# TensorE's batches written out instead of looped, blocks aligned behind the output projection, the last norm's sums and attention's set-up moved

## The chip, the cores and the metric

The kernel runs on one core of a Trainium2 chip. The metric is the time of one execution in device microseconds (us). The profile comes from one execution of the kernel that the hardware profiler recorded. In it, PE is TensorE's matmul, PEld its weight load (which can lie under a matmul), DVE is VectorE, ACT ScalarE, POOL GpSimd and SP SyncE; PEq, DVEq and so on are the engines' sequencers, which hand instructions to them.

## What is computed

The input `x` is (8, 512, 128): eight sequences ("batches") of 512 rows. Cut to what matters:

```python
xn  = layernorm(x)
out = x + global_attention(xn) + stack(xn)
# global_attention: 16 heads of 8, softmax over all 512 rows, projection Wo, bias bo
# stack: DEPTH = 6 layers, each
x = attn_layer(shift_tokens(x), Wqkv, q_scale, k_scale, Wo) + x
#   q, k l2-normed, scaled, rotated; 16 heads of 64; each window of 32 rows
#   looks at itself and the window before it
x = ffn_layer(shift_tokens(x), ln_g, ln_b, W1, b1, W2, b2) + x
#   layer norm, 128 -> 2*341, a * gelu(gate), 341 -> 128
```

Everything is fp32 at the matmuls of the stack.

## The kernel before

The program has four parts, each a block that all engines enter and leave together (a barrier between two parts).

1. `layer_norm_and_transpose` (L101) loads `x` into `res`, norms it, and turns it on TensorE into `xT` (channels by rows), which the stack works on in place. Its last DVE operation adds the attention's output bias `bo` to all of `res` (L177). Its SyncE queue also issues the loads of the stack's first weights and of the window mask. ScalarE casts the mask (L188) as its last work.
2. `global_attention` (L295) adds attention's result to `res`, in units over a pipeline of PE, DVE, ACT and POOL, with orders written out in the same manner as the stack's. It begins with the loads of its own weights (L367 to L370) and POOL's memsets of `at_stack` and `at_vs` (L390 to L397), and ends with the store of `res` to a DRAM buffer `kept`, on which SyncE waits before it leaves the block.
3. `windowed_stack` (L645) runs the six layers: 6 x 8 = 48 units, one for each batch of each layer. Each unit goes through the same stages: per 128-row tile the projections `q`, `k`, `v` (L1103), norm and rotation on ACT, DVE and POOL, transposes `qT`, `kT` (L1052), scores `s` (L1060, L1071), softmax, transposes `r`, products `va` and `vb` (L1086); then once per unit the output projection `wo` (L1126), `centre` (L1130), `var` (L1133), the FFN `h` (L1139) and `y` (L1144).
4. `add_up` (L1149): once the stack is done, `kept` has been fetched back over the weights' buffer; for each batch PE turns `xT` back (L1164), DVE adds it to the fetched rows (L1173), SyncE stores the sum.

The stack is software pipelined. Each engine has an order written out by hand (`PE_ORDER`, `DVE_ORDER`, ...): one pass over it is a step, and a stage marked `-` belongs to the unit before, `--` to the one before that. Step 0 runs only what unit 0 needs, and so on; step 48 and 49 run what is left of units 46 and 47. PE's step reads `... s0 wo- r0 qT1 kT1 vb0 va0 k3 centre- s1 var- v1`, then again from `kT2- q3- ...`. In PSUM four slots of two banks are shared by the stages, so a stage waits for the reader of what lay in its slot before; semaphores carry these waits and those for data.

How the steps become instructions differs by engine. On PE, steps 0 to 3 are written out, and then a hardware loop runs 11 times over four more steps:

```python
for first in range(RUN):                      # RUN = 4, L750
    step(first, 0, None, first, False)
eng.addr_align(FETCH)                         # L753, FETCH = 256
with eng.Fori(1, DEPTH * BATCH // RUN) as i:  # L754
    for s in range(RUN):
        if s:
            eng.addr_align(FETCH)             # L757
        step(RUN * i + s, ...)
```

The functions that the diff touches, and what calls them:

Of the kernel before, what the change touches and what calls it, by code (L numbers as in the profile page):

```python
# [100 lines left out]
def layer_norm_and_transpose(nc, io, res, xT, ident, early):  # L101

    with ExitStack() as ctx:
# [7 lines left out]
        bo = sb("ln_bo", [P, D])  # L111
# [10 lines left out]
        def _(sp):  # L122
# [4 lines left out]
            sp.dma_start(bo[:, :], io["bo_rows"]).then_inc(loaded, 16)  # L127
# [12 lines left out]
        def _(pool):  # L140
# [9 lines left out]
            pool.wait_ge(loaded, 32)  # L150
            nc.gpsimd.tensor_tensor(early.centring[:, :], ident[:, :], early.ones[:, :], ALU.subtract).then_inc(cleared, 1)
            pool.wait_ge(cleared, 12)
            for v in (early.va, early.vb):
                pool.memset(v[:, :, :, DH:VA], 1.0).then_inc(ready, 1)

        @block.vector
        def _(dve):
# [13 lines left out]
            for i in range(TILES):  # L171
# [3 lines left out]
            dve.wait_ge(xn_done, TILES)  # L175
            dve.wait_ge(loaded, 32)
# [4 lines left out]
        def _(act):  # L181
            act.wait_ge(agg_done, TILES + 1)
# [4 lines left out]
            act.wait_ge(early.S["mask_loaded"], 16)  # L187
            nc.scalar.copy(early.mask[:, :, :], mask32[:, :, :]).then_inc(early.S["const_ready"], 1)  # L188
            act.wait_ge(loaded, 32)
            for r in range(2):  # L190
                rows = slice(DH * r, DH * r + DH)
                nc.scalar.copy(early.unit16[rows, :], ident[rows, DH * r:DH * r + WIN]).then_inc(
                    early.S["const_ready"], 1)

        @block.tensor
        def _(pe):
            pe.wait_ge(loaded, 32)
# [97 lines left out]
def global_attention(nc, io, res, xT, ident, early):  # L295
# [6 lines left out]
    with ExitStack() as ctx:  # L302
        sb = lambda n, s, d=F32: ctx.enter_context(nc.sbuf_tensor(n, s, d))
        sem = lambda n: ctx.enter_context(nc.semaphore(n))
        w_qkv = sb("at_wqkv", [P, 3 * P])
        w_o = sb("at_wo", [P, P])
        bias = sb("at_bias", [P, 2 * P])
        bias_v = sb("at_bias_v", [P, 4, HD])
# [5 lines left out]
        stack = sb("at_stack", [P, 2, CH, SLOTS], BF16)  # L314
# [3 lines left out]
        vs = [sb(f"at_vs{i}", [P, HPT, 4, 32]) for i in range(DEEP)]  # L318
# [12 lines left out]
            "loaded", "cleared", "ident_done", "parts_link", "shift_link", "outputs_link", "shift_rows",  # L331
            "passed", "kept"]}
# [33 lines left out]
        def _(sp):  # L366
            sp.dma_start(w_qkv[:, :], io["at_wqkvT"]).then_inc(S["loaded"], 16)  # L367
            sp.dma_start(w_o[:, :], io["at_woT"]).then_inc(S["loaded"], 16)
            sp.dma_start(bias[:, :], io["at_bias"]).then_inc(S["loaded"], 16)
            sp.dma_start(bias_v[:, :, :].rearrange("p b d -> p (b d)"), io["at_bias_v"]).then_inc(S["loaded"], 16)  # L370

# [10 lines left out]
            for first, end in ((0, 24), (24, TILES)):  # L382
                wait(sp, "y_read", end - 1)
                sp.dma_start(kept[:, first:end, :], res[:, first:end, :]).then_inc(S["kept"], 16)
            sp.wait_ge(S["kept"], 32)

        @block.gpsimd
        def _(pool):
            credit(pool, S, AT_EVENTS, "pool")
            pool.memset(stack[:, :, :, :], 0.0).then_inc(S["cleared"], 1)  # L390
            for v in vs:
                pool.memset(v[:, :, :, :], 0.0).then_inc(S["cleared"], 1)
            pool.wait_ge(S["cleared"], 1 + DEEP)

            pool.memset(stack[:, 1, :, SHIFT_ROW:SHIFT_ROW + 3], -1.0).then_inc(S["cleared"], 1)
            for v in vs:
                pool.memset(v[:, :, :, HD:HD + 1], 1.0).then_inc(S["cleared"], 1)  # L397
            pool.wait_ge(S["cleared"], 2 + 2 * DEEP)
# [861 lines left out]
```

## Time and profile before

| what | value |
| --- | --- |
| time, median of 3 runs | 3597.51 us (3596.64 to 3598.01) |
| time of the profiled execution | 3596.61 us |
| its span (first to last recorded instruction) | 3594.8 us |
| PE busy | 3418.6 us, 95% of the span |
| DVE busy | 3173.1 us, 88% |
| ACT busy | 2346.6 us, 65% |
| POOL busy | 1507.8 us, 42% |

The program is one long pipeline, so the span splits along time: 28 us of layer norm, some 440 us of attention, some 3,100 us of the stack (48 steps of about 63 us), some 11 us of the last sums and their stores. A busy share near 100% over a stage says that this engine sets its pace; a gap before an instruction names in brackets what ended it.

### The profile page before, as it was taken

To read this page: it belongs to the slowest core of one execution; us is meant where nothing else is said; L and a number is where in the kernel's file an instruction comes from. 1 tells how busy PE (TensorE), PEld (TensorE's weight loads), DVE (VectorE), ACT (ScalarE), POOL (GpSimd) and SP (SyncE) were. 2 spreads that over 40 slices of the span, in tenths; PEclk is the share of its full clock that TensorE was granted. 3 is DMA by queue.
4 is the path that set the end of the run, shared out by engine and by line. 5 is a ranking of instruction groups with operands and counts; after the bars stand their busy time and mean duration, and the time that the engine had idled before them with its cause. 6 is when DMAs were issued, how large, how long until landed. Compare 5 with 4: busy or idle time off the path is not lost. (4 is left out here: it accounts for less than half of the span.)

```text
span 3594.8 us, 150765 instructions
## 1 busy us (share of the span) xinstructions
PE 3418.6 (95%) x64800; PEld 1945.6 (54%) x64800; DVE 3173.1 (88%) x3696; ACT 2346.6 (65%) x3217; POOL 1507.8 (42%) x924
## 2 busy tenths in 40 slices
PE   5999969999999999999999999999999999999997
PEld 2333335555555555555555555555555555555554
DVE  6999958889899898899889899898998989999894
ACT  3888746665766667666676666767666676666764
POOL 3333234344444444444444444444444434444441
PEclk7999979999999999999999999999999999999999
DMA  2000011111111111111111111111111111111112
GB/s 73 2 1 1 1 44 38 32 42 31 35 52 37 42 31 43 36 48 39 31 47 32 36 51 32 47 31 37 52 37 39 31 47 32 47 39 32 47 31 68
DMA packets 59837, 132.38 MB, mean 37 GB/s; under 512 B 10420, under 2 KB 33464, under 8 KB 59320
## 3 DMA queue, kind: packets, MB, share of 16 engines
q1 hardware_dynamic: 59320, 124.04, 11.9%
q8 instruction: 501, 8.21, 0.9%
q14 instruction: 16, 0.13, 0.0%
HBM read 23.58 MB, written 4.19 MB: 8 GB/s over the span
## 5 line engine op out<-in xcount | busy, mean ns | idle before, releaser
L1103 PE MATMUL slot<-w_qkv,xs 128*128 (+1 forms) x2304 | 1096.9, 606 | 34.4 <-ACT xs L955 30.5
L832 POOL TENSOR_TENSOR cosq<-cosq,sinq 128x1024 f32<-128x1024 f32 x384 | 904.7, 2368 | 442.1 <-DVE sinq L872 436.3
L827 POOL TENSOR_TENSOR half_sq<-sq 128x1024 f32<-128x1024 f32 x192 | 453.9, 2364 | 1302.3 <-ACT sq L963 1290.4
L1103 PEld LDWEIGHTS slot<-w_qkv,xs 128*128 128x128 f32 x2304 | 405.3, 191 | 410.8 <-issue 397.2
L870 DVE TENSOR_TENSOR cosq<-slot,table 128x1024 f32<-128x1024 f32 x384 | 468.5, 1220 | 67.2 <-ACT sq L963 60.7
L963 ACT ACTIVATE sq<-slot 128x1024 f32<-128x1024 f32 x384 | 393.5, 1025 | 193.9 <-PE slot L1103 193.7
L872 DVE TENSOR_TENSOR sinq<-slot,table 128x1024 f32<-128x1024 f32 x384 | 466.5, 1215 | 0.0
L898 DVE TENSOR_TENSOR qk<-cosq,ry 128x1024 f32<-128x1024 f32 x384 | 459.4, 1218 | 1.3 <-POOL cosq L832 1.3
L1052 PE MATMUL slot<-ident,qk 128*128 128x128 f32 x3072 | 399.4, 276 | 33.4 <-issue 16.3
L1052 PEld LDWEIGHTS slot<-ident,qk 128*128 128x128 f32 x3072 | 350.1, 142 | 149.4 <-issue 82.3
L1126 PE MATMUL slot<-oT,w_o 128*128 128x512 f32 x768 | 342.4, 599 | 2.4 <-DVE oT L923 2.4
L997 ACT COPY probT<-slot 128x1024 f32<-128x1024 f32 x192 | 194.2, 1012 | 221.7 <-PE slot L1052 221.7
L467 DVE TENSOR_REDUCE at_rowmax<-at_slot 128x2 f32<-128x1024 f32 x256 | 304.2, 1221 | 14.0 <-PE at_slot L562 13.6
L991 ACT ACTIVATE prob<-prob 128x1024 f32<-128x1024 f32 x192 | 203.5, 1060 | 168.6 <-DVE prob L907 167.4
L518 ACT ACTIVATE at_probs<-at_slot 128x1024 f32<-128x1024 f32 x256 | 256.0, 1028 | 72.5 <-PE at_slot L575 71.5
L1071 PE MATMUL slot<-kT,qT 64*32 64x64 f32 x24576 | 281.9, 225 | 6.3 <-issue 6.1
L1071 PEld LDWEIGHTS slot<-kT,qT 64*32 64x32 f32 x24576 | 278.2, 105 | 17.1 <-issue 7.4
L906 DVE TENSOR_REDUCE smax<-slot 128x16 f32<-128x1024 f32 x192 | 234.6, 1222 | 55.6 <-PE slot L1071 55.6
L916 DVE TENSOR_TENSOR o<-slot,rden 128x512 f32<-128x512 f32 x384 | 265.6, 692 | 13.2
L1139 PE MATMUL slot<-xs,w 128*114 128x512 f32 x576 | 272.1, 595 | 3.0 <-ACT xs L1031 3.0
L975 ACT COPY va<-slot 128x1024 f32<-128x1024 f32 x192 | 193.8, 1009 | 106.6 <-PE slot L1086 78.3
L980 ACT COPY qT<-slot 128x1024 f32<-128x1024 f32 x192 | 194.6, 1014 | 86.5 <-PE slot L1052 86.5
(120 smaller groups left out, 4684.0 us busy)
## 6 DMA issues: line engine op xcount, KB each, us to landing
vb<-va SPq DMA_DIRECT2D x192, 390.0 KB, 3.5
vb<-va SPq DMA_DIRECT2D x144, 130.0 KB, 3.7
w_qkv<-in_w_qkv SPq DMA_DIRECT2D x56, 192.0 KB, 3.0
w_o<-in_w_o SPq DMA_DIRECT2D x6, 512.0 KB, 5.0
w<-in_w SPq DMA_DIRECT2D x6, 342.0 KB, 5.0
res<-in_x SPq DMA_DIRECT2D x4, 512.0 KB, 6.1
out<-w_qkv SPq DMA_DIRECT2D x8, 256.0 KB, 3.1
kept<-res SPq DMA_DIRECT2D x1, 1536.0 KB, 8.4
```

Of the source, the lines that this page charges most:

```text
L467: nc.vector.reduce_max(rowmax[:, :, n], slot("max", n)[:, :, :], AX.X).then_inc(S["max_read"], 1)
L827: nc.gpsimd.tensor_tensor(half_sq[:, :, :], squares[:, :, 0, :], squares[:, :, 1, :], ALU.add).then_inc(S["folded"], 1)
L832: nc.gpsimd.tensor_tensor(cosq[:, side], cosq[:, side], sinq[:, side], ALU.add).then_inc(S["qk"[side] + "_added"], 1)
L870: nc.vector.tensor_tensor(cosq[:, side].rearrange("p h a d -> p h (a d)"), ps.rearrange("p h a d -> p h (a d)"), cos[:, None, :].broadcast ...
L872: nc.vector.tensor_tensor(sinq[:, side], ps[:, :, ::-1, :], sin.rearrange("p (a d) -> p a d", a=2)[:, None, :, :].broadcast_to([P, HEADS, ...
L898: nc.vector.tensor_tensor(qk[:, side], cosq[:, side].rearrange("p h a d -> p h (a d)"), ry[:, side * HEADS:(side + 1) * HEADS, None].broad ...
L963: nc.scalar.activation(sq[:, "qk".index(name)].rearrange("p h d -> p (h d)"), flat(name, n), ACT.Square).then_inc(S[name + "_squared"], 1)
L1052: last = nc.tensor.transpose(flat(kind, n)[:, c * P:(c + 1) * P], src[:, c * P:(c + 1) * P], ident[:, :])
L1071: last = nc.tensor.matmul(slot("s", t)[32 * g:32 * g + 32, r, (4 * a + n) * DH:(4 * a + n + 1) * DH], qT[rows, c, tok:tok + WIN], kT[t % 2 ...
L1103: last = nc.tensor.matmul(slot(kind, n)[:, i, :], xs[:, n * P:(n + 1) * P], w_qkv[:, unit // BATCH % 2, "qkv".index(kind), i * SEQ:(i + 1) ...
L1126: last = nc.tensor.matmul(slot("wo")[:, 0, :], w_o[:, c, :], oT[:, :, a, :, r, half, :], start=c == 0, stop=c == QCH - 1)
L1139: last = nc.tensor.matmul(slot("h", n)[0:JW, a, :], w_1[:, a, n, :], z[:, :], start=True, stop=True)
```

## The change

Three parts, in one diff.

**TensorE's steps.** All 48 steps are written out; there is no loop, and the waits' values are constants. There is one `addr_align(256)` ahead of step 0, and behind every `wo` an `addr_align(256, offset=160)`, which fills with NOPs until the next instruction is the 160th of a block (counted from 0). `passed(pe)` behind the waits of `s`, `va` and `vb` is gone.

**The last norm's sums.** The fourth part and its barrier are gone. In the last unit's steps PE turns back batches 0 to 3 ahead of `centre` and 4 to 6 ahead of `var`; DVE adds their sums behind the last `residual`, ahead of `z`; SyncE stores each. Batch 7 follows at the end.

**Attention's set-up.** Attention's four loads are issued in the first part, ahead of the mask's; so are POOL's memsets. The addition of `bo` to `res` moves behind unit 0's bias additions in attention, and each `y` addition waits for it. ScalarE's mask work stands ahead of its square root. The wait for the store to `kept` moves out of attention: SyncE waits for it ahead of the fetch, DVE ahead of each unit's first `turn`, whose output `oT` now lies first in the stack's memory, where `res` lay.

```diff
 class Ahead:   # new: at_wqkv, at_wo, at_bias, at_bias_v, at_bo, at_stack, at_vs, two semaphores
...
 layer_norm_and_transpose, sync:
             sp.dma_start(ident[:, :], io["ident"]).then_inc(loaded, 16)
-            sp.dma_start(bo[:, :], io["bo_rows"]).then_inc(loaded, 16)
+            sp.dma_start(ahead.w_qkv[:, :], io["at_wqkvT"]).then_inc(ahead.loaded, 16)
+            sp.dma_start(ahead.w_o[:, :], io["at_woT"]).then_inc(ahead.loaded, 16)
+            sp.dma_start(ahead.bias[:, :], io["at_bias"]).then_inc(ahead.loaded, 16)
+            sp.dma_start(ahead.bias_v[:, :, :].rearrange("p b d -> p (b d)"), io["at_bias_v"]).then_inc(ahead.loaded, 16)
+            sp.dma_start(ahead.bo[:, :], io["bo_rows"]).then_inc(ahead.loaded, 16)
 vector (last operation of the part):
-            nc.vector.tensor_tensor(res[:, :, :], res[:, :, :],
-                                    bo[:, None, :].broadcast_to([P, TILES, D]), ALU.add).then_inc(xn_done, 1)
 scalar (the lines with - come from behind the copies of xT):
+            act.wait_ge(early.S["mask_loaded"], 16)
+            nc.scalar.copy(early.mask[:, :, :], mask32[:, :, :]).then_inc(early.S["const_ready"], 1)
...
             act.wait_ge(agg_done, TILES + 1)
             nc.scalar.activation(std[:, :], std[:, :], ACT.Sqrt).then_inc(std_done, 1)
 global_attention, sync:
-                sp.dma_start(kept[:, first:end, :], res[:, first:end, :]).then_inc(S["kept"], 16)
-            sp.wait_ge(S["kept"], 32)
+                sp.dma_start(kept[:, first:end, :], res[:, first:end, :]).then_inc(early.S["kept"], 16)
 vector:
+                    if isinstance(g, int) and g == 0:
+                        nc.vector.tensor_tensor(res[:, :, :], res[:, :, :],
+                                                ahead.bo[:, None, :].broadcast_to([P, TILES, D]),
+                                                ALU.add).then_inc(S["bo_added"], 1)
 windowed_stack, units:
             if order is PE_ORDER:
-                for first in range(RUN):
-                    step(first, 0, None, first, False)
-
                 eng.addr_align(FETCH)
-                with eng.Fori(1, DEPTH * BATCH // RUN) as i:
-                    for s in range(RUN):
-                        if s:
-                            eng.addr_align(FETCH)
-                        step(RUN * i + s, (RUN * i + s) // BATCH, None, RUN + s, True)
+                for first in range(DEPTH * BATCH):
+                    step(first, first // BATCH, None, first, False)
 tensor:
+            def turn_back(first, end):
+
+                wait(pe, "y_read", LAST + end - BATCH)
+                for b in range(first, end):
+                    if b >= 4:
+                        pe.wait_ge(S["summed"], b - 3)
+                    for t in range(TPB):
+                        last = nc.tensor.transpose(sum_bank(b)[:, t * P:(t + 1) * P], xT[:, b, t * P:(t + 1) * P], ident[:, :])
+                    last.then_inc(S["sum_filled"], 1)
...
+                if ends and (kind, n) == ("centre", 0):
+                    for name in ("va", "vb"):
+                        wait(pe, name + "_read", LAST, TPB - 1)
+                    turn_back(0, 4)
+                if ends and (kind, n) == ("var", 0):
+                    turn_back(4, BATCH - 1)
+                if ends and (kind, n) == ("h", 0):
+                    pe.wait_ge(S["summed"], BATCH - 1)
...
-                    passed(pe)
...
                 last.then_inc(S[kind + "_filled"], 1)
+                if kind == "wo":
+                    pe.addr_align(FETCH, offset=BLOCK_AT)
             units(pe, PE_ORDER, stage)
+            turn_back(BATCH - 1, BATCH)
 vector:
+                    if isinstance(unit, int) and unit == LAST:
+                        add_sums(0, BATCH - 1)
```

How this moves instructions on PE shows at three places. The first is a step's first projection, ahead of the probabilities' transposes (names: `xs` the unit's shifted rows, `va` and `prob` of the unit before). Before, inside the loop:

```order
L1086 MATMUL slot<-va,probT 32x65 x16
L723 ISA [waits ws_xs_ready,ws_v_read]
L1103 ISA [waits ws_w_qkv]
L1103 MATMUL slot<-w_qkv,xs 128x512
L1103 ISA
L1103 MATMUL slot<-w_qkv,xs 128x512
L1052 MATMUL slot<-ident,prob 128x128 [waits ws_probs,ws_va_read]
```

The same place in a step of the changed kernel:

```order
L1115 MATMUL slot<-va,probT 32x65 x16
L1151 MATMUL slot<-w_qkv,xs 128x512 [waits ws_w_qkv,ws_v_read,ws_xs_ready]
L1151 MATMUL slot<-w_qkv,xs 128x512
L1081 MATMUL slot<-ident,prob 128x128 [waits ws_probs,ws_va_read]
L1081 MATMUL slot<-ident,prob 128x128 x7
```

The register instructions are gone, and the waits sit with the matmul. The second place is around the output projection (names: `oT` the turned attention output of the unit before, `kT`, `qT`, `prob`, `qk` those of the new unit). Before, inside the loop:

```order
L1071 MATMUL slot<-kT,qT 32x64 x64
L723 REGISTER_ALU [waits ws_k_read]
L1126 MATMUL slot<-oT,w_o 128x512 [waits ws_w_o,ws_turned]
L1126 MATMUL slot<-oT,w_o 128x512 x7
L1052 MATMUL slot<-ident,prob 128x128 [waits ws_probs,ws_s_read]
L1052 MATMUL slot<-ident,prob 128x128 x7
```

In the changed kernel:

```order
L1100 MATMUL slot<-kT,qT 32x64 x64
L1172 MATMUL slot<-oT,w_o 128x512 [waits ws_k_read,ws_w_o,ws_turned]
L1172 MATMUL slot<-oT,w_o 128x512 x7
L1193 ISA
L1081 MATMUL slot<-ident,prob 128x128 [waits ws_probs,ws_s_read]
L1081 MATMUL slot<-ident,prob 128x128 x7
```

`L1193 ISA` stands for the NOPs of `addr_align`: between the output projection and the transposes behind it there are now fillers, in every step. The third place is PE's end of the stack. Before, behind the last unit's `va`:

```order
L1126 MATMUL slot<-oT,w_o 128x512 [waits ws_vb_read,ws_w_o,ws_turned]
L1126 MATMUL slot<-oT,w_o 128x512 x7
L1130 MATMUL slot<-xs,centring 128x512 [waits ws_xs2_ready,ws_vb_read]
L1133 MATMUL slot<-sqc,ones 128x512 [waits ws_centered_sq]
L1139 MATMUL slot<-xs,w 114x512 [waits ws_qT_read,ws_w_1,ws_z_ready]
```

In the changed kernel:

```order
L1172 MATMUL slot<-oT,w_o 128x512 [waits ws_vb_read,ws_w_o,ws_turned]
L1172 MATMUL slot<-oT,w_o 128x512 x7
L1193 ISA
L1129 MATMUL slot<-ident,xT 128x128 [waits ws_y_read,ws_vb_read,ws_va_read]
L1129 MATMUL slot<-ident,xT 128x128 x15
L1176 MATMUL slot<-xs,centring 128x512 [waits ws_xs2_ready,ws_vb_read]
L1129 MATMUL slot<-ident,xT 128x128 [waits ws_summed,ws_y_read]
L1129 MATMUL slot<-ident,xT 128x128 x3
```

The fillers and sixteen transposes (four batches turned back) stand between the last output projection and its `centre`, twelve more behind it.

## Rows read from the trace of the kernel before

**Rows 1.** The page: busy time of PE, and granted clock in 40 slices.

```profile
PE 3418.6 (95%) x64800; PEld 1945.6 (54%) x64800; DVE 3173.1 (88%) x3696; ACT 2346.6 (65%) x3217; POOL 1507.8 (42%) x924
...
PEclk7999979999999999999999999999999999999999
```

**Rows 2.** Windows: stretch, length; PE, PEld, DVE, ACT, POOL busy; clock, DMA share, GB/s.

```profile
578.93:641.38 62.45, 62.18 (x1240) 37.25 (x1238) 57.26 (x63) 41.76 (x59) 28.19 (x12) 1.00 0.13 38
641.38:709.62 68.24, 64.65 (x1239) 38.13 (x1238) 57.45 (x63) 42.22 (x60) 28.19 (x12) 0.97 0.12 35
709.62:777.58 67.96, 63.85 (x1240) 38.33 (x1239) 57.35 (x63) 41.42 (x57) 28.21 (x12) 0.97 0.12 35
777.58:840.59 63.01, 62.20 (x1240) 37.25 (x1238) 57.30 (x63) 41.64 (x59) 28.16 (x12) 1.00 0.13 37
1222.03:1286.60 64.57, 62.39 (x1239) 37.21 (x1238) 57.28 (x63) 41.90 (x59) 28.20 (x12) 1.00 0.13 37
777.58:3509.22 2731.64, 2678.43 (x53235) 1600.58 (x53234) 2470.64 (x2697) 1794.97 (x2495) 1211.94 (x516) 1.00 0.14 39
```

**Rows 3.** Timeline, PE at a looped step's first projection: start, duration, idle before and releaser.

```profile
1371.91 1.55 PE L1103 MATMUL slot<-w_qkv,xs 128*128 x3 [0.57 <-ACT xs L955]
```

**Rows 4.** Lines and timeline, PE, the fillers at L753 and what follows them.

```profile
L753 PEldq NOP  x81: 13/13/13, 712.0 to 718.0; - x81
...
718.36 0.90 PE L1052 MATMUL slot<-ident,qk 128*128 128x128 f32 x3 [3.32 <-issue]
```

**Rows 5.** PE's sequencer behind an output projection, and PE's first transpose behind it.

```profile
L230 PEldq EVENT_SEMAPHORE  x2: 51/51/51, 632.1 to 632.2; - x2
...
635.22 1.04 PE L1052 MATMUL slot<-ident,prob 128*128 128x128 f32 x8
```

**Rows 6.** Timeline, PE in the scores of a written-out step.

```profile
659.63 0.58 PE L1071 MATMUL slot<-kT,qT 64*32 64x64 f32 x31 [2.02 <-issue]
```

**Rows 7.** Timeline of the program's start, and the page's row of one DMA.

```profile
7.15 0.43 SPq L129 DMA_DIRECT2D ln_mask<-in_mask  x1
14.42 0.23 ACT L183 ACTIVATE ln_std<-ln_std 128x32 f32<-128x32 f32 x1 [12.39 <-DVE ln_std L166]
23.40 4.43 DVE L177 TENSOR_TENSOR res<-res,ln_bo 128x4096 f32<-128x4096 f32 x1
24.60 1.05 ACT L188 CAST mask<-ln_mask 128x1024 bf16<-128x1024 f32 x1
28.45 1.28 ACT L495 ACT_TABLE_LOAD   x1 [2.45 <-PEq L103]
32.44 1.19 PE L540 MATMUL at_slot<-at_wqkv,at_xg 128*128 128x256 f32 x2 [8.36 <-POOL at_vs L397]
45.31 0.42 DVE L456 TENSOR_TENSOR at_qk<-at_slot,at_bias 128x256 f32<-128x256 f32 x1 [10.34 <-PE at_slot L545]
...
w_o<-in_w_o SPq DMA_DIRECT2D x6, 512.0 KB, 5.0
```

**Rows 8.** Timeline and sequencer, from attention's end to the stack's first projection.

```profile
468.06 0.29 DVE L489 TENSOR_TENSOR res<-res,at_slot 128x128 f32<-128x128 f32 x1 [1.39 <-PE at_slot L594]
...
L224 PEldq EVENT_SEMAPHORE  x14: 51/51/51, 472.1 to 474.1; - x14
...
475.50 7.08 PE L1103 MATMUL slot<-w_qkv,xs 128*128 128x512 f32 x12 [7.48 <-ACT xs L955]
```

**Rows 9.** Timeline of the program's end.

```profile
3556.08 7.13 PE L1126 MATMUL slot<-oT,w_o 128*128 128x512 f32 x16 [2.38 <-DVE oT L923]
3565.57 1.10 PE L1130 MATMUL slot<-xs,centring 128*128 128x512 f32 x2 [2.36 <-ACT xs L955]
3569.91 0.69 DVE L933 TENSOR_TENSOR xs<-slot,sqc 128x512 f32<-128x512 f32 x1 [5.96 <-ACT sqc L1027]
3583.10 0.75 DVE L942 SCALAR_TENSOR_TENSOR xT<-slot,vec,x 128x512 f32<-128x512 f32 x1 [3.00 <-PE slot L1144]
3589.23 1.28 DVE L1173 TENSOR_TENSOR w_qkv<-w_qkv,fin_ps 128x512 f32<-128x512 f32 x2 [0.15 <-PE fin_ps L1164]
```

More of the change, by code:

```diff
@@ L98, in fetch, with __init__, layer_norm_and_transpose @@
         sp.dma_start(self.kept(), io["kept"].rearrange("(n p) d -> p n d", p=P)).then_inc(self.S["fetched"], 16)
-def layer_norm_and_transpose(nc, io, res, xT, ident, early):
+class Ahead:
+    def __init__(self, nc, ctx):
+        sb = lambda n, s, d=F32: ctx.enter_context(nc.sbuf_tensor(n, s, d))
+        self.w_qkv = sb("at_wqkv", [P, 3 * P])
+        self.w_o = sb("at_wo", [P, P])
+        self.bias = sb("at_bias", [P, 2 * P])
+        self.bias_v = sb("at_bias_v", [P, 4, HD])
+        self.bo = sb("at_bo", [P, D])
+        self.stack = sb("at_stack", [P, 2, CH, SLOTS], BF16)
+        self.vs = [sb(f"at_vs{i}", [P, HPT, 4, 32]) for i in range(DEEP)]
+        self.loaded = ctx.enter_context(nc.semaphore("at_loaded"))
+        self.cleared = ctx.enter_context(nc.semaphore("at_cleared"))
+def layer_norm_and_transpose(nc, io, res, xT, ident, early, ahead):
     with ExitStack() as ctx:
@@ L186, in _ @@
                 nc.scalar.copy(xT[:, b, :], ps[b % 2][:, :]).then_inc(moved, 1)
[L187 to L193, printed above, removed]
         @block.tensor
         def _(pe):
-            pe.wait_ge(loaded, 32)
+            pe.wait_ge(loaded, 16)
             for b in range(BATCH):
@@ L313, in global_attention @@
         rest = sb("at_rest", [P, 2, CH, HD])
-        stack = sb("at_stack", [P, 2, CH, SLOTS], BF16)
+        stack, vs = ahead.stack, ahead.vs
         qs = [sb(f"at_qs{i}", [P, 2, CH, 32], BF16) for i in range(DEEP)]
         ks = [sb(f"at_ks{i}", [P, 2, CH, 32], BF16) for i in range(DEEP)]
-        vs = [sb(f"at_vs{i}", [P, HPT, 4, 32]) for i in range(DEEP)]
         rowmax = sb("at_rowmax", [P, 2, 8])
@@ L389, in _ @@
             credit(pool, S, AT_EVENTS, "pool")
[L390 to L398, printed above, removed]
+            pool.wait_ge(ahead.cleared, 2 + 2 * DEEP)
             def copy(dst, src):
@@ L640 @@
 FETCH = 256
-RUN = 4
+BLOCK_AT = 160
 WINDOWS = (0, 2, 1, 3)
@@ L727, in slot, with sum_bank @@
             return slots[SLOT[kind, n]]
+        LAST = DEPTH * BATCH - 1
+        SUM_SLOTS = [k for k in range(len(slots)) if k not in (SLOT["wo", 0], SLOT["centre", 0])]
+        def sum_bank(b):
+            return slots[SUM_SLOTS[b // 2 % 2]][:, b % 2, :]
         def flat(kind, n=0):
@@ L814, in _ @@
                 wait(sp, kind + "_filled", DEPTH * BATCH - 1, TPB - 1)
+            sp.wait_ge(S["kept"], 32)
             early.fetch(sp, io)
+            out = io["out"].rearrange("(n p) d -> p n d", p=P)
+            for b in range(BATCH):
+                sp.wait_ge(S["summed"], b + 1)
+                sp.dma_start(out[:, TPB * b:TPB * (b + 1), :], early.kept()[:, TPB * b:TPB * (b + 1), :]).then_inc(S["stored"], 16)
+            sp.wait_ge(S["stored"], 16 * BATCH)
         @block.gpsimd
@@ L859, in layer_tables, with add_sums @@
                 passed(dve)
+            def add_sums(first, end):
+                dve.wait_ge(S["fetched"], 16)
+                for b in range(first, end):
+                    dve.wait_ge(S["sum_filled"], b + 1)
+                    r = early.kept()[:, TPB * b:TPB * (b + 1), :]
+                    nc.vector.tensor_tensor(r, r, sum_bank(b).rearrange("p (t d) -> p t d", d=D), ALU.add).then_inc(
+                        S["summed"], 1)
             def rotate(side, t, unit):
@@ L1091, in products @@
                 return last
-            def stage(kind, n, unit, batch, before, starts, layer):
+            def turn_back(first, end):
+                wait(pe, "y_read", LAST + end - BATCH)
+                for b in range(first, end):
+                    if b >= 4:
[3 more added lines that the diff above has]
+                    last.then_inc(S["sum_filled"], 1)
+            def stage(kind, n, unit, batch, before, starts, layer):
+                ends = isinstance(unit, int) and unit == LAST
+                if ends and (kind, n) == ("centre", 0):
[6 more added lines that the diff above has]
+                    pe.wait_ge(S["summed"], BATCH - 1)
                 for filled, m, of in before:
```

85 lines of the change are left out of this document (31 added, 54 removed).

## The prediction, as it went on record

> **What bounds the kernel now.** I read the page first. PE is busy 95% of the span, and its clock is granted in full but for slices at the start and around the stack's start [rows 1]. So the stack runs at PE's pace, and what counts there is PE's work and the gaps before it. Then the windows, cut from one unit's centre matmul to the next, so that each is one step of about one batch [rows 2]. The reader is to see three kinds. An ordinary looped step takes 63.01 us with 62.20 of PE busy: 0.81 idle. A written-out step (578.93) takes 62.45 with 62.18 busy. Two written-out steps (641.38 and 709.62) take 68.24 and 67.96 with the clock at 0.97. A step with the loop's back edge takes 64.57. Next, PE's timeline within a step, for what ends its gaps: 0.57 of the looped step's idle time is ahead of the first projection [rows 3], which the registers' instructions and the wait for `xs` hold up; the difference 63.01 - 62.45 = 0.56 is the same gap. Last, the two ends of the stack, where PE isn't the bound but waits in a chain [rows 7 to 9].
>
> **What the fillers cost each.** The 81 NOPs of L753 are issued from 712.0 to 718.0, 0.075 us each, though each is recorded as 13 ns, and PE's next instruction then comes after a gap of 3.32 us [rows 4]. So PE sees of such a run what exceeds the lead of its sequencer. Behind an output projection that lead can be read: the sequencer gets to the instruction behind it at 632.1, and PE begins that at 635.22 [rows 5], 3.1 us.
>
> **How many.** By the counts of instructions, a step on PE is 2,476 + 34 = 2,510; ten blocks of 256 are 2,560, so 50 fillers stand behind each `wo`. From the place of the 81 and the number of instructions between the stack's start and them I work out that the stack begins at slot 129 of a block: the first align writes about 127 fillers. Counted on from there, the first `wo` (in step 1) is followed by 150 and the last one (step 48) by 161. Before, the loop had 56 per four steps.
>
> **The sum, part by part.** The basis is the profiled execution: span 3594.8, its time 3596.61, so 1.8 lie around the span; it is 0.9 below the median of 3597.51. I give differences.
>
> *Start of attention.* Before, `bo` is added from 23.40 for 4.43, the barrier follows, ACT's table load is at 28.45, and PE's first projection waits until 32.44 for POOL's memsets [rows 7]. After, loads and memsets lie under the norm. Against that, ACT does the mask ahead of the square root. Its load is issued four instructions later, 7.15 + 4 x 0.43 = 8.9; another load of 512 KB lands 5.0 after its issue, so it is there at 13.9; then 1.05 for the cast and two small copies of about 0.23 each (the row of ACT's small operation): the root starts at 15.4 to 15.5 instead of 14.42, and all behind it comes 1.05 later. The last copy of `xT` then ends at 24.60 + 1.05 = 25.65, barrier at about 26.0, table load 1.28, a copy for PE: first projection at 28.05 instead of 32.44. That is -4.4. The addition of `bo` (4.43) now stands behind unit 0's bias additions on DVE. DVE is idle 10.34 there before [rows 7], which hides it; if it doesn't lie in that gap it gives back up to 4.4. Bounds -5.4 and 0. Behind it on DVE are unit 0's parts and maxima, and PE waits for them.
>
> *End of attention.* DVE's last addition ends at 468.35, and PE's first credit comes at 472.1 [rows 8]: between them lie the store to `kept`, SyncE's wait for it and the barrier. The store leaves the path; a barrier of about 0.8 stays. -2.9, bounds -3.3 and -2.
>
> *The first align.* PE has 14 credits from 472.1 to 474.1, and its first projection at 475.50 is released by ACT's `xs` [rows 8]. 127 fillers take 9.5 us from the last credit, to 483.6 where 475.4 was reached: +8.4, with nothing to hide them since PE is empty. Bounds 0 and +9.5.
>
> *Step 1.* 150 fillers behind `wo` are 100 more than an ordinary step: +7.5, and 0.7 of the ordinary exposure, +8.2. After such a pause the clock is lower for a time: the two steps at 0.97 above are busy for 64.65 and 63.85 where 62.20 is usual [rows 2], so +1.5. Between them the new layout puts a whole block into one score stage, and scores can outrun the supply of instructions: a gap of 2.02 us of no other cause lies in the middle of the scores at 659.63 [rows 6]. I take +1.0, bounds 0 and 5.8. [...]
>
> *The steps in between.* Before, the 46 intervals from centre to centre are 62.45 + 68.24 + 67.96 + 2731.64 = 2930.29. In the last, 43 ordinary ones of 63.01 and ten back edges of 64.57 - 63.01 = 1.56 leave 2731.64 - 2709.43 - 15.6 = 6.6 for five starts of a layer, 1.32 each. After, a step is a written-out one, 62.45, plus what the 50 fillers show of themselves: 50 x 0.075 = 3.75, less the lead of 3.12, and 0.07 for the wait behind them, 0.7: together 63.15. Bounds for this exposure: 0 (if later gaps take it up, of which a written-out step has only 0.27) and 3.75 - 2.4 = 1.3. 46 x 63.15 + 6.6 = 2911.5: -18.8. So writing out saves 10 x 1.56 = 15.6 for the back edges, 43 x 0.56 = 24 for the registers, 5.8 + 5.5 for the two disturbed steps' excess, and the fillers take 46 x 0.7 = 32 of it back. The increments of `passed` that go are 0.05 each (as the 51 ns of [rows 5]) on a sequencer that is 3 us ahead of PE: nothing, and 0.05 for each of some twelve in a step if that lead were gone.
>
> *The tail.* The last `wo` starts on PE at 3556.08 [rows 9]. It lasts 7.13, and the sequencer leads its end by 3.1 as in [rows 5], so its matmuls are handed over by 3560.1; then 161 fillers take 12.1: 3572.2. The 16 transposes of the first four batches take 2.1 (8 take 1.04 in [rows 5]), `centre` starts at about 3574.4 instead of 3565.57, and `z` 4.34 us behind it as before: 3578.8 with the sums on DVE, +8.9. The four and three additions on DVE (0.64 each by the last of rows 9) fit between. Behind `y`, which ended at 3583.85, a barrier and eight sums until 3590.51 shrink to one transposed batch, one sum and one store: -5.2. With the clock after the pause +0.8: +4.5, bounds -6 and +9.
>
> *Sum.* -4.4 - 2.9 + 8.4 + (8.2 + 1.5 + 1.0) - 18.8 + 4.5 = -2.5 against 3597.51: 3595.0 us. A measurement of this kernel tells 0.2%, 7.2 us, from no change; this is within.
>
> **Rivals.**
>
> *P: the fillers don't reach the path.* If a run of NOPs is passed faster than 0.075 each (their records say 13 ns), or PE's queue holds more than 3.1 us of work at `wo`, then a step is 62.45 (-32), the first align costs nothing (-8.4), step 1 less 8, the tail less 8.9: down to about 3540, or 3563 where only the ordinary steps are spared. For it: the recorded durations, and that the exposure per step is a small difference of two larger numbers. Against it: 81 of them took 6.0 us, and the gap behind was 3.32 [rows 4]. Chance 0.17.
>
> *S: fetch stalls in every step.* The layout of a step relative to the blocks is now the same in all steps; where a boundary falls in a stage of short instructions, as the 64 score matmuls with their loads, the supply can be late. One such gap is 2.02 [rows 6]. If each step has one of 0.3 to 2 us, it is +14 to +92: 3609 to 3687. It decides from 0.2 us per step, where 46 x 0.2 = 9 lifts the sum over the bound. For it: the gap of 2.02 is in straight code. Against: the boundaries fall within six slots of where they fell in the step at 578.93, which has 0.27 us of idle in all [rows 2]. Chance 0.13, ending slower.
>
> *D: the set-up collides.* The mask's load, issued behind five others, lands later than 13.9, or `bo`'s addition pushes unit 0's chain on DVE: +4 to +10 on the sum, 3599 to 3605. Chance 0.08.
>
> *F: the sum as worked out*, its own range 3583 to 3605 by the bounds of its terms taken together (the step's exposure 0.4 to 0.9 alone moves it by -14 to +9). Chance 0.62.
>
> **How the numbers follow.** F gives faster 0.25, same 0.33, slower 0.04. P gives faster 0.17. S gives slower 0.13. D gives same 0.05, slower 0.03. Together 0.42, 0.38, 0.20. The range 3572 to 3614 leaves out most of P and the upper end of S.
>
> **What would show it.** In the profile after: some 2,660 NOPs at L1193 and some 127 at L764. From one centre matmul (L1176) to the next 63.1 to 63.2 us. A gap of about 0.7 behind each `wo`, ended by issue. The first stack projection at 480 to 481, a gap of about 8 behind the first `wo`, one of about 9 behind the last. PE's first attention projection at 28.0. It is wrong if the ordinary step is not at 63.15: at 62.5 it is P, above 63.4 with gaps amid scores or products it is S; and if ACT's root starts later than 16 it is D.

## The result, and the profile after

| | before | after |
| --- | --- | --- |
| time, median | 3597.76 us (4 runs) | 3555.62 us (4 runs, 3551.51 to 3556.89) |
| ratio | | 0.988 (95%: 0.9867 to 0.9893) |
| profiled execution: time, span | 3596.61, 3594.8 us | 3556.89, 3554.9 us |

The kernel is 1.2% faster, 39.9 us in the spans of the profiled executions. 3595.0 (3572 to 3614) was forecast: wrong, the time came out below the range. The page, answering to [rows 1]:

```profile
PE 3404.8 (96%) x64800; PEld 1947.4 (55%) x64800; DVE 3167.6 (89%) x3696; ACT 2344.7 (66%) x3218; POOL 1510.1 (42%) x924
...
PEclk7999979999999999999999999999999999999999
```

Windows from one centre matmul (L1176) to the next, answering to [rows 2]: an ordinary step, a layer's first step and the one behind it, and the 46 intervals together (columns as there):

```profile
593.53:655.83 62.30, 62.01 (x1239) 37.23 (x1238) 57.08 (x63) 41.63 (x59) 28.15 (x12) 1.00 0.13 38
967.33:1031.24 63.91, 62.02 (x1240) 37.24 (x1239) 58.46 (x69) 41.65 (x59) 28.18 (x12) 1.00 0.13 37
1031.24:1094.52 63.28, 62.28 (x1239) 37.35 (x1238) 57.17 (x63) 41.67 (x59) 28.17 (x12) 1.00 0.19 55
593.53:3471.59 2878.06, 2854.06 (x56950) 1714.17 (x56949) 2636.81 (x2883) 1917.15 (x2669) 1295.49 (x552) 1.00 0.14 40
```

Where 63.15 was forecast the step takes 62.30, and the 46 intervals are 52.2 shorter than the 2930.29 of before, where 18.8 was forecast. The reason stands around the output projection. These are rows of four views, the NOPs by line, PE's sequencer (as in [rows 5]), PE's and ACT's timeline:

```profile
L1193 PEldq NOP  x50: 13/13/13, 642.9 to 646.6; - x50
L251 PEldq EVENT_SEMAPHORE  x2: 51/51/51, 646.7 to 646.8; - x2
642.86 7.13 PE L1172 MATMUL slot<-oT,w_o 128*128 128x512 f32 x16
649.83 0.71 PE L1081 MATMUL slot<-ident,prob 128*128 128x128 f32 x5
645.59 1.06 ACT L1020 ACTIVATE prob<-prob 128x1024 f32<-128x1024 f32 x1 [1.46 <-DVE prob L931]
```

The first filler is issued at 642.9, as the output projection starts on PE: the sequencer has handed over all of its 32 loads and passes by then. The last is issued at 646.6, and the semaphore instruction that follows comes at 646.7. PE is busy until 649.99 and starts the transposes without a gap. The fillers are hidden whole, with 3.2 us to spare. In the kernel before, the semaphore instruction of [rows 5] was at 632.1, and the projection started on PE at 628.25: 3.8 us between them, as here. What it waits for is shown by ACT's row in the trace of before:

```profile
628.25 7.13 PE L1126 MATMUL slot<-oT,w_o 128*128 128x512 f32 x16
630.99 1.06 ACT L991 ACTIVATE prob<-prob 128x1024 f32<-128x1024 f32 x1 [1.45 <-DVE prob L907]
```

The exponentials end at 632.05, and the sequencer's record is at 632.1: it is the end of a wait for them. Here they end at 646.65, and the record is at 646.7. Both kernels, and written_unaligned below, show it in every one of the 46 steps: the record stands 0.04 behind the end of the exponentials. If the sequencer then was as early as it is now, it stood there from 628.3 on. The fillers take the place of this wait.

At the three places where fillers were costed one by one, they do show (NOPs by line; PE's timeline):

```profile
L764 PEldq NOP  x127: 13/13/13, 472.0 to 481.2; - x127
481.36 5.46 PE L1151 MATMUL slot<-w_qkv,xs 128*128 128x512 f32 x6 [12.68 <-issue]
L1193 PEldq NOP  x150: 13/13/13, 574.7 to 585.8; - x150
585.98 1.30 PE L1081 MATMUL slot<-ident,prob 128*128 128x128 f32 x5 [5.03 <-issue]
L1193 PEldq NOP  x161: 13/13/13, 3518.2 to 3530.1; - x161
3530.30 2.64 PE L1129 MATMUL slot<-ident,xT 128*128 128x128 f32 x16 [3.56 <-issue]
```

ACT's `xs` was ready at 473.2, so the first run costs 8.1. The counts 127, 150 and 161 are those of the prediction, and so are the 50 of each step: it worked them out from `addr_align` writing NOPs up to a place in a block of 256 instructions, and the counts bear that out. A filler takes 0.074. (The NOPs at L1193 are 2,611 in all, 150 + 46 x 50 + 161; the prediction's "some 2,660" has one step too many.)

The start of attention, answering to [rows 7], and behind it POOL's first operation in the kernel before:

```profile
14.88 1.28 ACT L211 ACT_TABLE_LOAD   x1
16.18 0.23 ACT L211 ACTIVATE ln_std<-ln_std 128x32 f32<-128x32 f32 x1
28.79 0.70 PE L547 MATMUL at_slot<-at_wqkv,at_xg 128*128 128x256 f32 x2 [2.96 <-ACT at_xg L508]
30.74 4.42 DVE L465 TENSOR_TENSOR res<-res,at_bo 128x4096 f32<-128x4096 f32 x1
30.88 4.54 POOL L403 TENSOR_SCALAR at_part<-at_qk 128x256 bf16<-128x256 f32 x1 [15.30 <-DVE at_qk L458]
40.13 1.92 PE L561 MATMUL at_slot<-at_ident,at_stack 64*64 64x64 bf16 x64 [10.05 <-POOL at_stack L403]
...
35.02 0.41 POOL L401 TENSOR_SCALAR at_part<-at_qk 128x256 bf16<-128x256 f32 x1 [2.69 <-DVE at_qk L456]
```

PE's first projection comes 3.65 earlier (28.79 for 32.44), but the stack's transposes at 40.13, as before (40.16). In between POOL's first operation starts 4.14 earlier and takes 4.54 where it took 0.41; it begins 0.14 behind DVE's addition of `bo` and ends 0.26 behind it. The root is late for two reasons: ACT is done with the mask's work at 14.9 (15.4 was worked out), and then it loads a table for 1.28, which the prediction had not counted.

### The profile page after: what moved, and what is told of

Read it like the earlier page. It is cut to its first block, busy times and chain, and to the rows that moved or that the text cites. A ratio compares the mean times of both kernels' runs of the same rounds, so it can differ in the third digit from the quotient of the medians.

```text
span 3554.9 us, 151466 instructions
## 1 busy us (share of the span) xinstructions
PE 3404.8 (96%) x64800; PEld 1947.4 (55%) x64800; DVE 3167.6 (89%) x3696; ACT 2344.7 (66%) x3218; POOL 1510.1 (42%) x924
## 4 chain that ended last, share of the span: by engine, by line
PE 75%; DVE 5%; ACT 3%; issue 3%; ACTq 0%; POOL 0%; DVEq 0%; POOLq 0%
PE slot L1151 28%; PE slot L1081 14%; PE slot L1172 10%; PE slot L1100 7%; PE slot L1185 6%; PE slot L1115 5%; PE slot L1089 2%; DVE smax L930 2%; DVE prob L931 2%; PE slot L1179 1%; ACT prob L1020 1%; PE slot L1176 1%; ACT xs L984 1%; DVE qk L922 1%; PE slot L1190 0%
## 5 line engine op out<-in xcount | busy, mean ns | idle before, releaser
L1151 PE MATMUL slot<-w_qkv,xs 128*128 128x512 f32 x2304 | 1094.4, 605 | 17.1 <-issue 12.7
```

What stands on the lines that cost most here:

```text
L1151: last = nc.tensor.matmul(slot(kind, n)[:, i, :], xs[:, n * P:(n + 1) * P], w_qkv[:, unit // BATCH % 2, "qkv".index(kind), i * SEQ:(i + 1) ...
```

## The experiments

The medians of before on the same chips are 3595.8 to 3597.0. The intervals between centre matmuls are from windows or PE's timeline.

### The steps: loop, fillers, place of the blocks

**old_loop** has TensorE's loop, its aligns and `passed` as in the kernel before, with the rest as changed.

> The changed kernel with TensorE's steps as before: steps 0 to 3 written out, then the loop of 11 times four steps with its aligns, and the increments of `passed`; set-up and last sums as changed. Theory L (writing out is worth the gaps of the loop, and fillers behind the output projection are free because the sequencer reaches them as that projection starts): steps of 63.0 with back edges as before, the 46 intervals of centre matmuls 2930 as before, no 12.68 gap ahead of the first projection; time about 3597.5 less what set-up and tail give. By the changed kernel's trace these give: attention's end -2.8, attention's start nothing (+0.7), tail about -7 - 4 = -11: 3584 to 3588. Rival A (the other two parts carry most of the gain): below 3575.

3589.32 us, ratio 0.9975 (0.9965 to 0.9985). The 46 intervals are 2929.23. So set-up and last sums are worth 0.25%, and TensorE's steps the rest, 34 us, from which the three long runs of fillers are already taken off. Rival A falls.

**loop_new_align** keeps the loop, and `passed` behind the waits of `s`, `va` and `vb` (not in this excerpt), and has the new aligns.

```diff
                 eng.addr_align(FETCH)
-                for first in range(DEPTH * BATCH):
-                    step(first, first // BATCH, None, first, False)
+                for first in range(RUN):
+                    step(first, 0, None, first, False)
+                with eng.Fori(1, DEPTH * BATCH // RUN) as i:
+                    for s in range(RUN):
+                        step(RUN * i + s, (RUN * i + s) // BATCH, None, RUN + s, True)
```

> The changed kernel with the loop of 11 times four steps put back, but with the new align behind every output projection and one ahead of step 0. Theory L: an ordinary looped step stays at 63.0 (62.3 and some 0.7 for the registers' instructions ahead of the first projection), back edges 1.5 more, steps 2 and 3 fall from 68 to about 62.5, so about 46 x 0.7 x 43/46 + 15 = 45 us above the changed kernel: 3597 to 3602. Rival A (it is the place of the align that makes a step 62.3): steps of 62.3 in the loop too, and the time 15 us above the changed kernel, 3571.

3641.77 us, ratio 1.0118 (1.0101 to 1.0135), above both forecasts. An ordinary looped step, and one with a back edge and a layer's start:

```profile
780.94:844.47 63.53, 62.45 (x1240) 37.26 (x1239) 57.28 (x63) 41.66 (x59) 28.19 (x12) 1.00 0.13 37
971.36:1039.13 67.77, 62.73 (x1240) 37.15 (x1238) 58.54 (x69) 41.87 (x59) 28.21 (x12) 1.00 0.12 35
```

The steps stay above 63, as Theory L said, and the back edge costs more from here: the gap behind it is 3.07 us (PE L1085 at 980.25) where it was 1.38 (at 1228.81) in the loop of before. Over all ten it is 2.75 to 3.13 here, 0.95 to 1.63 before. The gain comes with writing out; with the loop, the new place of the aligns loses. This run also tells what `passed` is worth: its first two intervals are written out, with the aligns of the changed kernel, and take 62.38 and 62.40 where 62.30 is usual without `passed`, some 0.1 a step.

**written_unaligned** leaves out the align behind the output projection.

> The changed kernel without the align behind the output projection (the one ahead of step 0 stays), so each step shifts against the blocks by 50 instructions. Theory L: the fillers cost nothing where they stand, so leaving them out saves nothing in an ordinary step, only 5.0 in step 1 and 5 in the tail; what is seen is the cost of bad places of the block boundaries: some steps at 62.3, others with gaps of 1 to 3 us amid scores or products; sum +20 to +80: 3570 to 3630. Rival M (my forecast's term: fillers show with 0.7 or more per step): 62.3 falls to 61.6 in well placed steps. Rival N (boundaries cost nothing in straight code): 3545.

3632.14 us, ratio 1.0094 (1.0076 to 1.0111): 76 us above the changed kernel. Two steps and all 46 intervals:

```profile
778.04:840.34 62.30, 62.01 (x1240) 37.19 (x1239) 57.16 (x63) 41.68 (x59) 28.14 (x12) 1.00 0.13 38
587.34:652.51 65.17, 62.52 (x1240) 37.41 (x1239) 57.29 (x63) 41.68 (x58) 28.14 (x12) 1.00 0.13 36
587.34:3548.34 2961.00, 2877.44 (x56950) 1718.97 (x56948) 2638.88 (x2883) 1916.56 (x2667) 1295.11 (x552) 1.00 0.13 38
```

The best step has no fillers and takes 62.30, the same as with 50 of them: they cost nothing. Others take up to 69.76. To see where, I counted instructions through PE's records and marked those at which a new block of 256 begins. All gaps of 1 us and more that aren't waits for data stand on such a record. There are 30 of them (1.2 to 2.5 us) at the 439 boundaries between 600 and 3500; at 25 to 27 of the 30 (two stand at the limit) the block just finished or the one before it had been run through in under some 4 us. Of the 394 with less than 0.3, some 60 are like that. Short blocks thus stand ahead of nearly every stall here, but not each short block stalls, and the limit was read off after the fact. An example, where the boundaries are at 646.4, 650.44 and 655.27:

```profile
650.44 0.32 PE L1115 MATMUL slot<-va,probT 64*32 64x65 f32 x7 [1.82 <-issue]
655.27 0.42 PE L1100 MATMUL slot<-kT,qT 64*32 64x64 f32 x22 [0.31 <-issue]
```

This kernel also settles what the semaphore record means, since nothing stands between the projection and the transposes. The sequencer's record and ACT's exponentials in two of its steps:

```profile
637.47 7.13 PE L1172 MATMUL slot<-oT,w_o 128*128 128x512 f32 x16
640.20 1.06 ACT L1020 ACTIVATE prob<-prob 128x1024 f32<-128x1024 f32 x1 [1.45 <-DVE prob L931]
L251 PEldq EVENT_SEMAPHORE  x2: 51/51/51, 641.3 to 641.4; - x2
...
2180.52 7.13 PE L1172 MATMUL slot<-oT,w_o 128*128 128x512 f32 x16
2183.14 1.06 ACT L1020 ACTIVATE prob<-prob 128x1024 f32<-128x1024 f32 x1 [1.84 <-DVE prob L931]
L251 PEldq EVENT_SEMAPHORE  x2: 51/51/51, 2184.2 to 2184.4; - x2
```

Where the exponentials end 0.1 earlier against the projection, so does the record: it follows them, and not the projection.

In the changed kernel's steady steps no block takes less than 4.0 us.

**block_at_32** sets BLOCK_AT = 32, all else as changed.

> The changed kernel with BLOCK_AT = 32 instead of 160: the same number of fillers at the same place, block boundaries 128 instructions elsewhere. Theory S2 (a boundary costs what the stage around it leaves uncovered; in the kernel without aligns the steps whose output projection lay at slots 66 and 16 took 64.6 and 65.1): steps of 64.6 to 65.1, sum about +115, 3670. Rival (only the order of the work and the fillers matter): 62.3, 3555.

3546.46 us (one execution beside 3595.78), steps of 62.30: the expectation fails. It had read the cost of a place from steps without fillers. Here a block begins amid the fillers: the last of the 50 is issued 4.05 to 4.82 behind the start of the projection instead of 3.7, and the projection of 7.13 hides that too. That this is why the expected stalls are absent is likely, but not shown. A layer's second step takes 62.31 there, not 63.28:

```profile
1025.03:1087.34 62.31, 62.00 (x1239) 37.18 (x1238) 57.15 (x63) 41.68 (x59) 28.16 (x12) 1.00 0.19 56
587.34:3460.70 2873.36, 2852.73 (x56949) 1710.57 (x56948) 2635.79 (x2883) 1917.01 (x2669) 1295.37 (x552) 1.00 0.14 40
```

By the same count one block per step is run through in 2.4 to 2.6 us there, without a stall. The rest of its gain is the first run of fillers, 22 instead of 150.

**block_at_88** sets BLOCK_AT = 88.

> The changed kernel with BLOCK_AT = 88. Shifting the block boundaries by 72 over the changed kernel's trace gives three blocks per step that TensorE runs through in 1.4 us, amid scores. Theory S3 (a block run through in under about 4 us leaves the next too little time, 1.2 to 2.5 us each, as in 27 of the 30 stalls of the kernel without aligns): 2 to 6 us per step, steps of 64.3 to 68.5, 3650 to 3840. Rival (with the fillers in each step the sequencer is always early enough, as at 32): 62.3, 3550 to 3556.

3654.11 us, ratio 1.0153 (1.0138 to 1.0169). Ordinary steps of 64.1 to 66.2, 2986.50 for the 46; each has a gap of 1.5 to 2.1 in the scores, as here:

```profile
588.76:653.12 64.36, 62.25 (x1239) 37.28 (x1238) 57.07 (x63) 41.73 (x59) 28.15 (x12) 1.00 0.13 37
...
622.84 0.32 PE L1100 MATMUL slot<-kT,qT 64*32 64x64 f32 x8 [1.79 <-issue]
```

So the place of the blocks moves the kernel by some 100 us. Of the three short blocks in a step one stalls.

**fillers_ahead_of_wo** has the same 50 fillers ahead of the output projection's waits:

```diff
+                if kind == "wo":
+                    pe.addr_align(FETCH, offset=127)
                 for filled, m, of in before:
                     wait(pe, filled + "_read", of, m)
...
-                if kind == "wo":
-                    pe.addr_align(FETCH, offset=160)
```

> The changed kernel with the same 50 fillers per step ahead of the output projection's waits instead of behind it (offset 127, so that the blocks fall as before on all the rest). Theory L: there the sequencer is only about the short score stage (1.5 us) ahead of TensorE, so of the 3.7 us some 2.2 to 3.7 show in each step: 64.5 to 66.0, sum +100 to +170: 3655 to 3725. Rival C (NOPs cost TensorE nothing wherever they stand): 3555.

3795.16 us, ratio 1.0544 (1.0525 to 1.0563): +240 where 100 to 170 was expected.

```profile
598.27:665.88 67.61, 63.76 (x1239) 37.79 (x1238) 57.17 (x63) 41.68 (x59) 28.12 (x12) 0.97 0.12 35
665.88:731.78 65.90, 62.05 (x1239) 37.19 (x1238) 57.16 (x63) 41.66 (x59) 28.13 (x12) 1.00 0.13 36
...
651.24 2.78 PE L1174 MATMUL slot<-oT,w_o 128*128 128x512 f32 x4 [3.56 <-issue]
```

The gap of 3.56 is nearly all of the fillers' 3.7; and in 22 of 36 ordinary steps, as in the first row, the clock is granted at 0.97 and the step is 1.7 us longer; in two more it is granted at 0.95, and they are 2.7 longer. Rival C falls.

**fillers_306** has one block of fillers more behind the output projections of units 9 to 16 (an align to offset 161 ahead of the one to 160).

> The changed kernel with 306 fillers instead of 50 behind the output projections of units 9 to 16 (one block more, all else against the blocks as it was). Theory L: 306 x 0.075 = 22.9 us from the start of the projection, which lasts 7.1: a gap of 15.8 in each of these eight steps and some 2 us of lower clock behind it, 3555 + 8 x 18 = 3700 (3680 to 3715). Rival C: 3555.

3704.1 us (one execution). Eight steps have a gap like this one, and take 79.7 to 81.6:

```profile
1247.65 1.94 PE L1081 MATMUL slot<-ident,prob 128*128 128x128 f32 x8 [15.69 <-issue]
```

306 fillers of 0.0745 each, less 7.1, are 15.7. So the lead is 7.1 us, the whole of the output projection, and not 3.1.

### The two ends

**no_first_no_last** drops the align ahead of step 0 and the last unit's.

> The changed kernel without the align ahead of step 0 and without the one behind the last unit's output projection. The stack then starts at slot 129 of a block, and the first output projection needs 21 fillers instead of 150, so all later steps lie against the blocks as in the changed kernel. Theory L (fillers cost only where the sequencer has no lead): the first projection comes at 473.3 instead of 481.4 (-8.1), the gap of 5.03 behind the first output projection is gone (-5.0), the one of 3.56 behind the last is gone and centre comes 5.1 earlier: 18 us in sum, 3537; steps 0 and 1 may lose 1 to 3 us to badly placed blocks. Rival C (NOPs cost nothing anywhere): 3555.

3536.87 us, ratio 0.9831 (0.9815 to 0.9847), 18.7 below the changed kernel. First projection at 472.94, 8.4 earlier; first centre at 575.87, 17.7 earlier, since besides the gap of 5.03 one of 1.63 in step 1's scores (at 555.5) is gone and the clock over these steps is 0.89, not 0.87; steps of 62.30; the last centre 11.0 behind its output projection's start instead of 14.6.

**start_better** moves two things at the start, with the last norm and the steps as changed.

```diff
                     if isinstance(g, int) and g == 0:
+                        wait(dve, "stacked", 0)
                         nc.vector.tensor_tensor(res[:, :, :], res[:, :, :],
...
+            act.wait_ge(agg_done, TILES + 1)
+            nc.scalar.activation(std[:, :], std[:, :], ACT.Sqrt).then_inc(std_done, 1)
             act.wait_ge(early.S["mask_loaded"], 16)
```

> The changed kernel with two edits at the start: on DVE the addition of `bo` waits until POOL has built unit 0's stack, and on ScalarE the square root stands ahead of the mask's copies. Theory D1 (what took the set-up's gain is POOL's first operation, 4.54 us instead of 0.41 while DVE adds `bo` in fp32 over the whole of `res`, and the root's late table load, 1.28): POOL's copy back at 0.41, the stack's transposes on PE at 34.3 instead of 40.1 and all behind them 5.5 to 5.8 earlier: 3550. Rival D2 (the start is bound by something else, such as the loads' landing): the transposes stay at 38 or later, 3554 to 3556.

3551.9 us, ratio 0.9868 (0.9851 to 0.9884). On the timeline POOL's operation is back at 0.41 and the stack's transposes come at 34.89 instead of 40.13:

```profile
14.57 0.23 ACT L204 ACTIVATE ln_std<-ln_std 128x32 f32<-128x32 f32 x1 [12.55 <-DVE ln_std L192]
29.76 0.41 POOL L403 TENSOR_SCALAR at_part<-at_qk 128x256 bf16<-128x256 f32 x1 [14.36 <-DVE at_qk L458]
34.78 4.43 DVE L466 TENSOR_TENSOR res<-res,at_bo 128x4096 f32<-128x4096 f32 x1 [5.07 <-POOL at_stack L403]
34.89 1.92 PE L562 MATMUL at_slot<-at_ident,at_stack 64*64 64x64 bf16 x64 [5.93 <-POOL at_stack L403]
```

The stack's first projection is 5.6 earlier (475.77 for 481.36). The median says 3.7; the profiled execution loses the difference in the last unit, whose scores have a gap of 6.01 (2.80 in the changed kernel's).

**best** has the edits of both.

> The edits of no_first_no_last and of start_better together: no align ahead of step 0, none behind the last output projection, the addition of `bo` behind POOL's first stack, the square root ahead of the mask's copies. If their gains add: 18 to 19 us and 5.2 us below the changed kernel, ratio to the kernel before 0.9831 less 0.0012 to 0.0015: 3532 us. Rival (the start's gain is lost again by the stack's begin): 3537.

3525.78 us, ratio 0.9801 (0.9788 to 0.9814). It beats both kernels. The gains add, and the time is 6 us below the 3532 expected. In the profiled executions the first projection comes 7.28 earlier than in no_first_no_last (465.66 for 472.94), where start_better had gained 5.59; why is open.

**best_148** is best with BLOCK_AT = 148.

> As best, with BLOCK_AT = 148 instead of 160, so 9 fillers behind the first output projection instead of 21 and the same 50 in each step. Counted over the changed kernel's trace, no block of 256 takes TensorE less than 3.95 us at 144 to 160. Theory S3 (only blocks that are run through in under about 4 us stall): steps of 62.3 as at 160, and the time as best, within 5 us; whether the 0.5 to 1.0 us that each layer's second step still loses in scores (none at BLOCK_AT = 32) goes too is open: 3528 to 3533. Rival S2 (160 was a lucky place among many bad ones): steps above 62.5 and 3545 or more.

3533.27 us, ratio 0.9822 (0.9804 to 0.984). Steps of 62.3, but for two that take 65.93 and 66.02 in the profiled execution, each with a gap of 2.05 in its scores (at 1227.74 and 2418.53). Both gaps stand where a block begins, and the two blocks ahead of each took 6.4 and 6.8 us; no block of this kernel's ordinary steps takes less than 4.1. So Theory S3 does not hold: a stall needs no short block. Why these two is open; by the intervals of the ratio it isn't told from best.

## Why the prediction was wrong

By its own steps, in the profiled executions (negative is faster):

| term | forecast | measured |
| --- | --- | --- |
| attention's start | -4.4 | 0.0 |
| attention itself | 0 | +0.7 |
| attention's end | -2.9 | -2.8 |
| first align | +8.4 | +8.0 |
| steps 0 and 1 up to the first centre | +10.7 | +8.7 |
| the 46 intervals | -18.8 | -52.2 |
| the tail | +4.5 | -2.3 |
| sum | -2.5 | -39.9 |

At attention's end a barrier of about 0.8 was taken to stay: in the changed kernel DVE's last addition ends at 469.01, and the first records of the other engines' sequencers behind the barrier are at 469.8.

**The step that failed** is "PE's sequencer leads by 3.1 us behind an output projection", and with it the exposure of 0.7 for each of 46 steps, 32 us. The mechanism, a run of NOPs shows by what exceeds the lead, was right: it gives 15.7 for 306 fillers, nearly all of 3.7 where the lead is short, and 5.03 for 150 (there the first filler came 0.9 behind the projection's start). What was wrong is the reading of [rows 5]. The time of a semaphore instruction in the sequencer's records was taken for its arrival, where it is the end of its wait. The lead had to be read from an instruction that waits for nothing, and ACT's row beside it would have shown the wait. The lead is 7.1, and the 50 fillers show nothing of themselves. The same error oversized the fillers of step 1, 5.03 where 8.2 was forecast; its scores' gap (1.63 for 1.0) and the lower clock took 1.2 of that back.

**Rival P** was the right one, for one of its two reasons: PE's queue holds more than 3.1 us of work at `wo`. Its other reason, that NOPs are passed faster than 0.075, is refuted by the runs of 127, 150 and 161, which took 0.073 to 0.075 each. Its range for "only the ordinary steps are spared" ended at 3563; most of what is left is the tail, 6.8 below its forecast. It had a chance of 0.17, and no argument of the prediction had picked the right one of its two reasons.

**The loop.** 43 looped steps fell from 63.01 to 62.31, 0.70 each where 0.56 was taken from the one undisturbed step. The instructions that went show in the records of PE's sequencer in the stack: for registers, before, 506 at L230, L719 and L723, of 32 to 95 ns each, and at the same waits of the changed kernel (L251, L726, L730) none; for `passed` 862 (L711) before and 288 (L718) after, with a median of 51 ns. Some 0.1 of the 0.70 is `passed`, by loop_new_align, which the prediction put at nothing. With 43 x 0.70 = 30.1, 15.6 for the ten back edges and 11.7 for the three steps of before that were written out the saving is 57.4; the starts of the layers give 5.2 of it back (11.8 for five instead of 6.6). Of the 11.8, 4.6 lie in each layer's second step, 63.28 where 62.31 is usual, with a gap of 0.70 in its scores; at BLOCK_AT = 32 it is gone, and the 46 intervals are 4.7 shorter.

**Rival S** did not come true in this layout, and was real nonetheless: without aligns 83 us, at BLOCK_AT = 88 108 us over the 46 intervals, both slower than the kernel before. Most boundaries show next to nothing even without aligns: 394 of 439 have under 0.3 us, against 30 with 1.2 to 2.5. The gap behind a back edge depends on the layout too, 1.38 in one and 3.07 in the other. The argument for the low chance, that the boundaries stay within six slots of those in a step without a stall, fits what was measured, but is no proof: at BLOCK_AT = 32 they are 128 slots away and don't stall either, and 12 slots away, in best_148, two steps do.

**Rival D** came true in part: the price was named ("gives back up to 4.4"), but DVE's idle time was taken as enough cover. Its sign came true by another way than its own: the root started at 16.18, later than 16, for a table load and not for a late mask. `bo`'s addition did lie in DVE's gap, and POOL paid for it, 4.13 us. start_better shows it by moving the addition, though it moves the root too; the two are separate rows of its trace. The prediction asked only what the addition does to DVE's chain. The rows show what it does to POOL: DVE started 0.14 earlier, for 4.42, and POOL ended 0.26 behind it, after 4.54 for an operation of 0.41. By what means the one holds the other, the rows don't show.

**The tail.** The last interval is 4.8 longer where 8.9 were forecast (the lead again); what follows `centre` is 7.1 shorter, where 4.4 were.

## What to carry to other kernels

In this kernel padding was free where the engine's queue was full of long instructions (50 fillers, 3.7 us, behind a projection of 7.13), and cost nearly all of itself elsewhere (3.56 of 3.7, 8.1 of 9.2): put it behind the longest matmuls, and drop it where nothing repeats. Read how far a sequencer is ahead from an instruction that waits for nothing. Where the blocks of 256 fell in the written-out scores and products decided more than the loop had cost: 62.30 a step at BLOCK_AT = 160 and 32, 64.1 to 66.2 at 88, up to 69.76 without aligns. Try several places, since no rule found here tells a good one. An addition on DVE as large as that of `bo` (fp32, 128x4096, 4.42 us) is to be tried where POOL is idle, not only where DVE is: moved there, it left POOL's operation at 0.41 instead of 4.54.

## What the runs showed of the hardware that was not expected

- DVE's addition over 128x4096, placed where DVE was idle, held a POOL operation for its own length: 4.54 us for 0.41.
- The same instructions with the block boundaries elsewhere took 62.30 or 64.1 to 66.2 us a step.
- A gap of 3.56 us in each step had the clock granted at 0.97 or 0.95 in two steps of three: 4.9 us a step in all (224 over 46) for a pause of 3.6.
- Some gaps where a block begins go with heavy DMA traffic. In the changed kernel's last unit the scores stop for 2.80 us while `kept` is fetched (DMA share 1.00 and 293 GB/s from 3500 to 3506); in start_better they stop for 6.01 and go on 0.25 behind the landing of that fetch, in the changed kernel they go on ahead of it. The gap of 0.70 in a layer's second step follows a layer's weights (DMA share 0.70 from 1055 to 1060). No run moved these loads, so that they delay the blocks is not shown; the two gaps of best_148 had less such traffic (DMA share 0.24 in the 8 us ahead of each, where it is 0.59 ahead of the gap that ends at 1063.9).
- A copy on ScalarE ahead of the square root brought a second table load of 1.28 us (at 14.88, after one at 0.75); with the root first, in start_better, there is only the one at 0.74 ahead of it.
